# The attention product as two matmuls over values' high and low parts, with the sum moved to ScalarE and VectorE

## The diff under test

The values are laid out so that the high and the low part of a batch's spread values stand side by side, 64 columns each, and one stationary operand holds both. Each batch's attention product is then two matmuls (moving the high and the low part of the probabilities) in place of three. PSUM partitions 0 to 63 get the part of the high values, 64 to 127 that of the low values (low by low is now included). Their sum is made in SBUF (`soft`): ScalarE copies the low rows (`o_copy_lo`), VectorE adds the high rows from PSUM (`o_total`), ScalarE copies the sum to the high part, and VectorE subtracts for the low part, these two now once per half over 128 partitions, and not twice over 64. In groups 2 to 6 query piece 0 of the next group moves from behind `scores` 1 to before the output product. GpSimd spreads the values in two instructions of half the size, and its memset of `vdiag` is gone.

```diff
-        vdiag = sb("vdiag", [P, (2 * GB + 1) * 4 * HD], F32R)
+        vdiag = sb("vdiag", [P, GB, 2, 4 * HD], F32R)
...
+        def av_part(half, q, s):
+
+            return avbank[q][64 * s:64 * s + 64].rearrange("p a (b h s) -> p h s (a b)", b=2, h=HC)[:, 4 * half:4 * half + 4]
+
+        def o_sum(q):
+
+            return soft[:, q, :].rearrange("p (h n) -> p h n", h=PH)
...
 def attend(b, q):
...
-                    vs = [vdiag[:, (s * GB + n) * 4 * HD:(s * GB + n + 2) * 4 * HD] for s in (HI, LO)]
-                    ps = [probsT[:, s, n].rearrange("p a b -> p (a b)") for s in (HI, LO)]
-                    mm = split_mm(avbank[q][:, m // 2, m % 2 * GT:(m % 2 + 1) * GT],
-                                  vs[HI], vs[LO], ps[HI], ps[LO], True, True)
+                    v_both = vdiag[:, n].rearrange("p s n -> p (s n)")
+                    for s in (HI, LO):
+                        mm = pe.matmul(avbank[q][:, m // 2, m % 2 * GT:(m % 2 + 1) * GT], v_both,
+                                       probsT[:, s, n].rearrange("p a b -> p (a b)"), start=s == HI, stop=s == LO)
...
 TensorE, groups 2 to 6
                     kv(g + 1)
+                    queries(g + 1, 0)
                     pe.wait_ge(out_add, NQ * (b - 1) + 1)
                     out_proj(b, 0)
...
                 scores(g, 0)
                 scores(g, 1)
-                queries(g + 1, 0)
+                if first:
+                    queries(g + 1, 0)
                 scores(g, 2)
...
 ScalarE
-            def o_split(b, q):
+            def o_copy_lo(b, q):
                 act.wait_ge(av_mm, NQ * b + q + 1)
                 for half in range(2):
-                    copy(o_part(b, HI, half, q), av_part(half, q)).then_inc(o_hi, 1)
+                    copy(o_sum_part(half, q), av_part(half, q, LO)).then_inc(o_copy, 1)
+
+            def o_split(b, q):
+                act.wait_ge(o_add, 2 * (NQ * b + q + 1))
+                copy(o_all(b, HI, q), o_sum(q)).then_inc(o_hi, 1)
...
                 b = g - 1
+                o_copy_lo(b, 0)
+                o_copy_lo(b, 1)
                 o_split(b, 0)
                 o_split(b, 1)
...
 VectorE
+            def o_total(b, q, half):
+                dve.wait_ge(o_copy, 2 * (NQ * b + q) + half + 1)
+                dve.tensor_tensor(o_sum_part(half, q), av_part(half, q, HI), o_sum_part(half, q), add)\
+                   .then_inc(o_add, 1)
+
             def o_rest(b, q):
-                dve.wait_ge(o_hi, 2 * (NQ * b + q + 1))
-                for half in range(2):
-                    dve.tensor_tensor(o_part(b, LO, half, q), av_part(half, q),
-                                      o_part(b, HI, half, q).bitcast(F32), sub).then_inc(o_lo, 1)
+                dve.wait_ge(o_hi, NQ * b + q + 1)
+                dve.tensor_tensor(o_all(b, LO, q), o_sum(q), o_all(b, HI, q).bitcast(F32), sub).then_inc(o_lo, 1)
...
+                o_total(b, 0, 0)
+                o_total(b, 0, 1)
+                o_total(b, 1, 0)
                 o_rest(b, 0)
+                o_total(b, 1, 1)
                 o_rest(b, 1)
```

More of the change, by code:

```diff
@@ L133, in q_half, with o_all @@
             return q_x[:, s, :].rearrange("p (b c s) -> p b c s", b=GB, c=PH)[:, :, 2 * k:2 * k + 2, :]
-        def av_part(half, q):
-            return avbank[q][0:64].rearrange("p a (b h s) -> p h s (a b)", b=2, h=HC)[:, 4 * half:4 * half + 4]
+        def av_part(half, q, s):
+            return avbank[q][64 * s:64 * s + 64].rearrange("p a (b h s) -> p h s (a b)", b=2, h=HC)[:, 4 * half:4 * half + 4]
+        def o_sum(q):
+            return soft[:, q, :].rearrange("p (h n) -> p h n", h=PH)
+        def o_all(b, s, q):
+            return o_of(b)[:, s, :, q * P:(q + 1) * P]
         def is_last(b):
@@ L180, in out_row, with o_sum_part @@
             return sc[q] if is_last(b) else row[q]
-        def o_part(b, s, half, q):
-            return o_of(b)[64 * half:64 * half + 64, s, :, q * P:(q + 1) * P].rearrange("p h (s b) -> p h s b", b=4)
+        def o_sum_part(half, q):
+            return o_sum(q)[64 * half:64 * half + 64].rearrange("p h (s b) -> p h s b", b=4)
         def c1_part(s, q):
@@ L244, in build @@
             sem("s_rec"), sem("s_norm"), sem("s_tr"), sem("p_hi"), sem("p_lo01"), sem("p_lo23"))
-        av_mm, o_hi, o_lo = sem("av_mm"), sem("o_hi"), sem("o_lo")
+        av_mm, o_copy, o_add, o_hi, o_lo = sem("av_mm"), sem("o_copy"), sem("o_add"), sem("o_hi"), sem("o_lo")
         wo_mm, x1_add = sem("wo_mm"), sem("x1_add")
@@ L334, in _ @@
             load_weight("worg")
-            sp.wait_ge(zeroed, 3)
+            sp.wait_ge(zeroed, 2)
             sp.wait_ge(kv_hi, 1)
@@ L511, in attend @@
                     n = 4 * q + m
-                    vs = [vdiag[:, (s * GB + n) * 4 * HD:(s * GB + n + 2) * 4 * HD] for s in (HI, LO)]
-                    ps = [probsT[:, s, n].rearrange("p a b -> p (a b)") for s in (HI, LO)]
-                    mm = split_mm(avbank[q][:, m // 2, m % 2 * GT:(m % 2 + 1) * GT],
-                                  vs[HI], vs[LO], ps[HI], ps[LO], True, True)
+                    v_both = vdiag[:, n].rearrange("p s n -> p (s n)")
+                    for s in (HI, LO):
+                        mm = pe.matmul(avbank[q][:, m // 2, m % 2 * GT:(m % 2 + 1) * GT], v_both,
+                                       probsT[:, s, n].rearrange("p a b -> p (a b)"), start=s == HI, stop=s == LO)
                 mm.then_inc(av_mm, 1)
             def out_proj(b, q):
-                pe.wait_ge(o_hi, 2 * (NQ * b + q + 1))
-                pe.wait_ge(o_lo, 2 * (NQ * b + q + 1))
+                pe.wait_ge(o_hi, NQ * b + q + 1)
+                pe.wait_ge(o_lo, NQ * b + q + 1)
                 for c in range(PH):
@@ L593, in _ @@
             mix(1)
-            pe.wait_ge(zeroed, 3)
+            pe.wait_ge(zeroed, 2)
             pe.wait_ge(agg_done, 1)
@@ L879, in _ @@
             kv_split(0)
-            act.wait_ge(zeroed, 3)
+            act.wait_ge(zeroed, 2)
             act.wait_ge(kv_lo, 1)
@@ L935, in _ @@
             coef_exp(b)
+            o_copy_lo(g, 0)
+            o_copy_lo(g, 1)
             o_split(g, 0)
@@ L957, in _ @@
             pool.memset(kdiag[:].bitcast(F32).rearrange("p a b c -> p (a b c)"), 0.0).then_inc(zeroed, 1)
-            pool.memset(vdiag[:].bitcast(F32), 0.0).then_inc(zeroed, 1)
             pool.memset(xphase[:, :, :, 0:P + 2:P + 1].bitcast(F32), 0.0).then_inc(zeroed, 1)
@@ L989, in v_spread @@
             def v_spread(g):
-                pool.wait_ge(zeroed, 3)
+                pool.wait_ge(zeroed, 2)
                 pool.wait_ge(v_tr, g + 1)
@@ L994, in v_spread @@
                     pool.wait_ge(av_mm, NQ * g)
[L995 to L1000, removed]
+                for s in (HI, LO):
+                    last = pool.tensor_tensor(
+                        vdiag[:, :, s, :].rearrange("p b (c d) -> p b c d", c=4),
+                        vnat.rearrange("p (s b e) -> p s b e", s=2, b=GB)[:, s, :, HD:2 * HD].unsqueeze(2)
+                        .to_broadcast((P, GB, 4, HD)),
+                        kp("quad").unsqueeze(1).unsqueeze(3).to_broadcast((P, GB, 4, HD)), ALU.mult)
+                last.then_inc(v_ready, 1)
             def heads(ap):
@@ L1493, in _ @@
             coef_3(b)
+            o_total(g, 0, 0)
+            o_total(g, 0, 1)
+            o_total(g, 1, 0)
             o_rest(g, 0)
+            o_total(g, 1, 1)
             o_rest(g, 1)
```

## The program it belongs to

```python
q = (hidden_states @ Wq).reshape(b, s, NUM_HEADS, HEAD_DIM)
kv = hidden_states @ Wkv
k, v = (kv[..., :HEAD_DIM], kv[..., HEAD_DIM:])
scores = jnp.einsum('bqhd,bkd->bhqk', q, k) * scale
...
attn = jax.nn.softmax(scores, axis=-1)
out = jnp.einsum('bhqk,bkd->bqhd', attn, v).reshape(b, s, h)
return out @ Wo
...
x = x + _L0_attn_ref(_L0_cond_ref(...), ...)
x = x + _L0_ffn_ref(_L0_cond2_ref(x, ...), ...)
```

## The kernel as it stood

| what | value |
|---|---|
| median of 3 runs | 390.12 us (387.92 to 391.19) |
| the profiled execution | 389.7 us, span 387.9 us |
| mean granted TensorE clock | 0.991 |
| PE busy | 363.5 us (94%), 2200 matmuls |
| DVE busy | 280.8 us (72%) |
| ACT busy | 149.6 us (39%) |
| POOL busy | 160.5 us (41%) |

### Profiler output for the unedited kernel

The page is one execution under the profiler, slowest core; times in us unless marked ns, Lnnn a source line. Parts: engine busy times, 40 slices in busy tenths (PEclk is TensorE's granted clock), DMA queues, the critical chain, the costliest instruction groups (busy, mean ns, idle before and its releaser), DMA issues.

```text
span 387.9 us, 6193 instructions
## 1 busy us (share of the span) xinstructions
PE 363.5 (94%) x2200; PEld 321.0 (83%) x2200; DVE 280.8 (72%) x495; ACT 149.6 (39%) x277; POOL 160.5 (41%) x140
## 2 busy tenths in 40 slices
PE   3999789897999999999999999999999996899996
PEld 2689678786898998989898998889898985797795
DVE  2858998876687948985788848994589747785343
ACT  4645754461325422642336321551244413431200
POOL 4486755875346305660447215730246025410000
PEclk9999999998999999999999999999999998999999
DMA  8838104010322112410340022110341003202101
GB/s 277 308 95 294 29 20 144 2 27 3 108 84 82 29 53 82 135 27 0 108 143 28 18 84 92 41 27 0 125 148 21 8 29 108 81 2 81 54 29 54
DMA packets 22642, 29.87 MB, mean 77 GB/s; under 512 B 2400, under 2 KB 12768, under 8 KB 22624
## 3 DMA queue, kind: packets, MB, share of 16 engines
q1 hardware_dynamic: 21872, 28.18, 22.5%
q10 hardware_dynamic: 752, 1.45, 1.1%
HBM read 19.13 MB, written 8.39 MB: 71 GB/s over the span
## 4 chain that ended last, share of the span: by engine, by line
PE 70%; DVE 2%; DMA 2%; ACT 1%; issue 1%; POOL 0%; SPq 0%
PE rows L401 9%; PE feat L401 8%; PE rows L403 8%; PE rows L402 8%; PE feat L402 8%; PE feat L403 8%; PE score L401 4%; PE score L403 4%; PE score L402 4%; PE aux L401 2%; PE aux L402 2%; PE aux L403 2%; PE aux L541 1%; DMA swap<-x 1%; PE score L456 1%
## 5 line engine op out<-in xcount | busy, mean ns | idle before, releaser
L1008 POOL TENSOR_TENSOR soft<-soft,smx 128x512 f32<-128x512 f32 x32 | 33.7, 1052 | 49.7 <-DVE smx L1230 49.5
L995 POOL TENSOR_TENSOR vdiag<-tmp,keep 128x1024 fp32r<-128x1024 f32 x8 | 15.8, 1971 | 88.6 <-PE aux L403 88.5
L767 ACT ACTIVATE soft<-soft 128x512 f32<-128x512 f32 x32 | 20.1, 630 | 66.5 <-POOL soft L1008 66.3
L1019 POOL TENSOR_TENSOR soft<-soft,srec 128x512 f32<-128x512 f32 x32 | 35.7, 1119 | 14.5 <-DVE srec L1237 14.2
L401 PE MATMUL feat<-y,wd 128*128 128x256 f32 x128 | 36.7, 287 | 0.0
L401 PE MATMUL feat<-c,wq 128*128 128x256 f32 x128 | 36.6, 286 | 0.0
L402 PE MATMUL feat<-y,wd 128*128 128x256 f32 x128 | 36.2, 283 | 0.0
L403 PE MATMUL feat<-y,wd 128*128 128x256 f32 x128 | 36.2, 283 | 0.0
L403 PE MATMUL feat<-c,wq 128*128 128x256 f32 x128 | 36.2, 283 | 0.0
L402 PE MATMUL feat<-c,wq 128*128 128x256 f32 x128 | 36.1, 282 | 0.0
L724 ACT ACTIVATE probsT<-soft 128x512 fp32r<-128x512 f32 x32 | 19.9, 631 | 23.7 <-DVE soft L1248 23.6
(11 more groups left out here) (236 smaller groups left out, 1133.2 us busy)
## 6 DMA issues: line engine op xcount, KB each, us to landing
xin<-swap SPq DMA_DIRECT2D x16, 256.0 KB, 2.5
x<-in_x SPq DMA_DIRECT2D x14, 256.0 KB, 2.6
swap<-x SPq DMA_DIRECT2D x14, 256.0 KB, 2.4
out<-x SPq DMA_DIRECT2D x14, 256.0 KB, 2.0
staging<-in_x SPq DMA_DIRECT2D x6, 512.0 KB, 4.4
kdiag<-kv_hl SPq DMA_DIRECT2D x60, 32.0 KB, 2.0
wq_raw<-in_wq SPq DMA_DIRECT2D x2, 512.0 KB, 8.5
wo_raw<-in_wo SPq DMA_DIRECT2D x2, 512.0 KB, 10.7
```

The source lines that it names most:

```text
L767: act.activation(soft[:, p, :], soft[:, p, :], ACT.Exp).then_inc(s_exp, 1)
L995: pool.tensor_tensor(vdiag[:, 0:2 * GB * 4 * HD].rearrange("p (n c d) -> p n c d", c=4, d=HD), vnat.rearrange("p (n e) -> p n e", e=2 * HD ...
L1008: pool.tensor_tensor(s, s, smx[:, p, :].unsqueeze(2).to_broadcast((P, 2 * HC, SEQ)), ALU.subtract).then_inc(s_sub, 1)
L1019: pool.tensor_tensor(s, s, srec[:, p, :].unsqueeze(2).to_broadcast((P, 2 * HC, SEQ)), ALU.mult).then_inc(s_norm, 1)
```

## Expected

It took TensorE, busy 42 of 42 us in a steady group, as the bound. Groups 2 to 6 at +1.7 us, the last but one gaining 0.5 and the last losing 0.7 made about +2 us: 391.5 us, range 385 to 396.

## On the chip

Change in run time: +1.6%.

The changed kernel takes 396.45 us (median of 4, 395.59 to 397.22) against 390.65 us of the kernel before beside it (median of 4, 387.92 to 391.71): ratio 1.0163, 95% interval 1.0127 to 1.0199. It is 1.6% slower. The profiled executions have spans of 394.2 and 387.9 us, 6.3 us apart. By the starts of the attention products these are -0.7 up to the first one, -0.2 in the first group, +5.0 in groups 2 to 6, +0.4 in group 7 and +1.7 from there to the end.

The account below looks back on a forecast made before the run.

Parts of the forecast that it names:

- Eight matmuls fewer give 0.96 us a group: Attention product on TensorE: eight fewer matmuls at 0.12 us each take off 0.96 us per group, 7.7 us over eight groups.
- The output product waits 0.4 us more: Before the output product: TensorE arrives at 4.8 us, the sum and split allow 5.1 to 5.4, a wait of about 0.4.
- The scores wait 0.9 us, since the query piece no longer stands between them: Scores on TensorE: scores 2 waits 0.3 us for the first shift, scores 3 another 0.6 for the second.
- VectorE's 1.4 us more fit in its idle 10 us: VectorE, each group: 1.4 us of added work fits in its 10 us of idle time.
- the +0.3 that the forecast had for a steady group: Each of groups 2 to 6: -0.96 us saved, +0.4 at the output product, +0.9 in the scores, or +0.3.
- Groups 2 to 6: +1.7 us: Groups 2 to 6 together: +0.3 us each from saved matmuls and the two new waits, +1.7 in all.
- The first group gains nothing, the last but one gains 0.5: First group: about no gain, as softmax feeds its product; last but one group: a gain of 0.5 us.
- The last loses 0.7: Last group: the output product has only 12 matmuls of cover, so about 0.7 us is lost.
- The way to the other side, most of the 7.7 us arriving because VectorE runs ahead to the shifts: Output product and scores: TensorE's delay lets VectorE run ahead, waits stay short, 384 us; faster by over 1% had chance 0.25.

## Afterwards

### Why the prediction was wrong

It forecast 391.5 us (385 to 396, most likely within 1%), and 396.45 was measured, 1.6% slower. Its own sum of +2 us, put on the 390.12 us of the kernel before, gives 392.1; no term stands for the 0.6 between. By the spans the change cost 6.3 us. The main cause of the outcome is the sum of the two row blocks (the product with the values' high part and that with the low part): with the query piece in its old place, the kernel with the sum took 397.7 us, and the same kernel without the sum, the low values' part left out, 385.56 us. The sum delays the output product, and it delays what stands behind it in the order of ScalarE and VectorE: the attention residual (the output product added to x), the exchange through DRAM and the convolution. Together that is more than the matmuls saved.

- *Eight matmuls fewer give 0.96 us a group.* Right: 0.12 us a start, and without the sum, with the query piece in its old place, the same two matmuls make the kernel 1.1% faster than before (385.56 against 389.65 us).
- *The output product waits 0.4 us more.* The wait came, of 0.35 us in all. Only 0.24 of it is new, as the kernel before had 0.11: with the query piece of 1.44 us put ahead there, the product started 5.74 us after the attention product, and not 4.41 + 1.44 = 5.85.
- *The scores wait 0.9 us, since the query piece no longer stands between them.* Right: 0.92 us in the changed kernel, and the same when the piece alone was moved in the kernel before. Moved alone it cost 2.7 us by the medians (392.36 against 389.65).
- *VectorE's 1.4 us more fit in its idle 10 us.* This is the step that failed. With it the prediction put at nothing all that the sum delays behind the output product, and a group's idle time on one engine does not show that. The first residual started 10.35 us after the attention product, not 8.46, so the exchange behind it ended later, and the convolution waited 0.66 us more in a steady group (group 4, from one attention product to the next). In the kernel before, the convolution's last input came 1.2 us earlier than its first matmul needed it. In the changed kernel that input came 2.05 us later and TensorE itself 0.2; 2.05 - 1.2 - 0.2 leaves the 0.66.
- *Why the residual was late by 1.89 us.* VectorE's own added work was not what held it. ScalarE's copy of x comes behind the sum's copies in its order and was 1.89 us later; GpSimd's two subtractions of x follow it; and VectorE's two small steps of the mix, right in front of the residual, end only when GpSimd's do. With the copy of x moved into ScalarE's idle 1.5 us between the two halves' sums, these steps shrank from 2.24 to 0.43 us, the residual started 8.59 us after the attention product, and the wait at the convolution went in all four groups of the loop (2 to 5), which took 43.07 us each. That is 0.2 more than before, close to the +0.3 that the forecast had for a steady group: the two waits it counted were all that was left.
- *Groups 2 to 6: +1.7 us.* It was +5.0 (2.35, 0.71, 0.95, 0.87, 0.15 by the distances between attention products). The second group pays most: there one write of the exchange took 3.2 us in place of 2.3, and with no time to spare all of it reached the convolution, whose halves waited 1.4 and 0.6 us more.
- *The first group gains nothing, the last but one gains 0.5.* The first gained 0.2, and 0.7 more came before it, for which the forecast had no term. The last but one lost 0.4: its output product waited 1.3 us more, since ScalarE and VectorE were still at the hidden layer's split and began the sum late.
- *The last loses 0.7.* It lost 1.7 to the end: 0.7 at the output product as forecast (1.67 of wait less 0.96), and 1.0 at the two halves of its convolution, the same missing term. GpSimd has no part there: its residual came 1.25 us later with GpSimd idle.
- *The way to the other side, most of the 7.7 us arriving because VectorE runs ahead to the shifts* (VectorE's first step on each score), did not come. The first shift started 0.92 us after the scores' first matmul, before 0.93. With the copy of x moved, VectorE was even idle for 1.67 us ahead of the second residual, waiting for the output product, and the scores still took 3.70 us: the shift comes behind that residual and needs the first scores, and both come after the product, so being early did not help.

The Trainium skill, "SBUF — State Buffer", section "Who interferes with whom", says that a VectorE instruction with two SBUF inputs contends with a GpSimd one that reads SBUF, that casts can take VectorE's two-port mode and then contend too, and that whoever is first keeps the shared port pair for its whole instruction. The traces agree: the same subtraction of 64 elements took 0.23 us with GpSimd idle (in the kernel with the copy of x moved) and 1.24 beside its subtraction (in the changed kernel), ending 0.08 us behind it; the cast took 0.20 and 1.00 us. With the copy of x moved, GpSimd's two subtractions ran beside VectorE's subtraction for the output product instead and took 3.01 us in place of 2.54, which fits the same rule with VectorE first.

Not isolated, and so open: what takes the exchange's write from 2.3 to 3.2 or 3.4 us in some groups. From the issue of a group's first write to that of the read behind it, single cases took 3.24 us in the changed kernel, 2.82 and 3.31 with the query piece back in its old place, 3.36 with the copy of x moved and 2.73 in the kernel before, in different groups, so it does not hang on the change alone. The second group of the changed kernel:

```profile
109.90 0.38 SPq L315 DMA_DIRECT2D swap<-x  x1
113.14 0.34 SPq L320 DMA_DIRECT2D xin<-swap  x1
```

### What to carry to other kernels

Idle time of an engine is worth something only at the place in its order where the new work is put: find the next step behind it that starts a transfer, and count from there to the engine that waits. When a matmul is saved by handing a sum to ScalarE and VectorE, cost the whole way to the next matmul and every step queued behind the added ones on both engines: here VectorE had room for its share, and it was a copy queued behind ScalarE's share that made 1.89 us of delay, against 0.96 us saved. Such a copy can move into a wait that the new work leaves on its engine. Moving an independent piece of TensorE work to cover such a wait only moves the wait, if another place needed that piece.

### What the runs showed of the hardware

- Two tiny VectorE steps (64 elements, 0.20 and 0.23 us with GpSimd idle or just done) took 2.24 us beside GpSimd's subtractions, so a step that delays GpSimd's work can delay VectorE's too, with no semaphore between them.
- TensorE's granted clock was 0.55 over 3.7 us, most of them at the lower level of 1.2 GHz, when it resumed after a wait of 2.37 us in the last group of the kernel with the copy of x moved, and 0.54 after a wait of 3.13 us in the last but one group of the kernel before. The nine matmuls of a convolution half then took 3.7 us, where 2.1 was usual at 1.00. Such a wait costs more than its own length.
- An instruction over 128 partitions and one over 64 take the same time at 512 elements: 0.69 us and 0.68 us on VectorE, 0.63 us and 0.61 us on ScalarE. So joining the two halves of a copy or a subtraction into one instruction saved the time of one of them.
- The busy time of TensorE hid part of its waits: 1.07 us idle in the records of a group whose starts show 1.82 us of new waits (0.24, 0.92 and 0.66). The Trainium skill, "Perfetto Trace Analysis", section "Identifying the Most-Contended Engine", calls the matmul busy share a poor measure of how close a kernel is to its limit, as pipelined instructions look smaller in the trace. The trace agrees that the share misleads, but the other way: the records of 0.28 us start every 0.12 us, and their overlap makes TensorE look busier than it is.
